# A graph and expert layer: a third of the destination nodes aggregated from gathered rows instead of the dense matrix

## The chip, the cores and the metric

One core of one Trainium2 chip. The time is that of one execution on the device in microseconds; three runs of the kernel before have a median of 1139.7 us. Times below are from one profiled execution, in which every instruction has a start and a duration. TensorE is PE (PEld its weight loads), VectorE DVE, ScalarE ACT, GpSimd POOL, and SyncE, which issues most transfers, SP.

## The reference

A graph layer of two convolutions over 3125 nodes of 256 features and 53125 edges sorted by destination, and then a layer of eight experts. All in f32.

```python
def _hconv(x, src, dst, ew, w1, b1, w2, b2, g, b):
    h = jax.nn.relu(x @ w1 + b1)
    msg = ew[:, None] * h[src]
    agg = jax.ops.segment_sum(msg, dst, num_segments=x.shape[0])
    h = agg @ w2 + b2
    return jax.nn.relu(_bn(h, g, b))        # _bn: batch norm over the nodes
...
x1 = x + relu(_bn(_hconv(relu(_bn(_hconv(layernorm(x), ...))), ...)) + layernorm(x))
out = x1 + experts(layernorm(x1))           # top 1 of 8 experts, 490 places each
```

Each node has one edge from itself and 50000 more edges are drawn at random (25000 in both directions), so a node has 17 incoming edges in the mean. The destinations are in order, so the edges of neighbouring nodes lie beside each other.

## The kernel before

**Start.** `x` is loaded and normalized by rows, transposed, and multiplied by `w1` (`hidden_T`, L601) and, ahead of the sum over edges instead of behind it, by `w2` (`hidden_w2`, L615). DVE copies the products to `rows[:, t, 0:D]` (`hidden_rows`, L1056): tile t holds the hidden rows of nodes 128t to 128t+127. PE alternates two PSUM banks here and waits for the copy two before (`hw_out`).

**Edge lists.** The nodes are taken in 625 groups of five (`PER`). The list of a group is a slot of 128 places. PE counts where each group starts (`count_before`, L670: 128x128 weights times one column of ones), POOL gathers the edges of each group by indirect DMA (L483, L490: 128 groups to a wave, five waves), DVE splits the source into tile and place in the tile and zeroes weights of other groups' edges (`slots_prepared`, L1077 to L1083), and PE and ACT turn the lists around into `slotT`, one column a group. `all_counted` sums the edges that found a place. If any did not (`late > 0`), a slow path adds them; every engine branches on that number, and PE waits for it (`late_ready`) before the first aggregation.

**Matrix and aggregation.** The sum over edges is a dense product with a 3125 x 3200 matrix, built in blocks of destination nodes: 120, seven times 400, and 205 nodes (`QB` counts quads of 20 nodes). For a quad (four groups) DVE writes four one-hot matrices of the edge's place in its tile (L1103) and four of tile and node with the weight (L1105), PE multiplies them (`quad`, L628, four products of 128x128 by 125 columns), and ACT copies the result into block b's matrix `A[b % 2]` (`quad_copy`, L872). An f32 product is two instructions of PE, each with a weight load. `aggregate` (L652) then takes for each block 25 tiles x 2 halves of the features, a step each: the weights are 128 features of a tile's rows, and the columns are the block's nodes. In layer 1 the quads of block b+1 are placed between the steps of block b (a quad each 2.1 steps), and the finished block is stored to HBM by SP (L404). Layer 2 builds nothing: it goes through the blocks backwards and SP loads the stored ones again in five pieces (L420). ACT copies each block's two halves out of PSUM (`z_copy`, L882).

**Normalization.** For each layer DVE takes statistics of each block and half as it is done (L1205), then ACT applies scale and offset in 18 chunks (two halves of nine blocks, L944) while DVE takes the next statistics; then a second normalization, in layer 1 by ACT (L946), in layer 2 by DVE with the residual `xres` and then ACT (L1248, L949). `xres` is loaded over the space of `A` when the last aggregation is done. Statistics, application and the residual go by the same chunks.

**Experts.** Transposition back (L744), gate, scatter of rows to the experts by POOL (L546), and the experts' products (L809, L824). The change does not touch them.

Each engine works through its own list in order; all orders are written out by hand, with semaphores between them.

## Time and profile before

| | before |
|---|---|
| median of three runs | 1139.7 us (1138.77 to 1141.99) |
| profiled execution, its time | 1138.33 us |
| its span, first to last instruction | 1136.6 us |
| mean granted clock of TensorE | 0.948 of 2.4 GHz |
| busy: PE, DVE, ACT, POOL | 1007.4, 548.1, 335.8, 101.6 us |

Busy time counts a stretch once if several instructions overlap in it. PE's instructions do overlap, so the mean duration of one is more than the distance from one start to the next. The granted clock of a stretch is a mean: 1.00 is 2.4 GHz throughout, 0.50 is 1.2 GHz.

### The profile page before, as it was taken

How to read it: one execution, taken by the hardware profiler on the slowest of the kernel's cores; microseconds unless marked ns; L12 is line 12 of the kernel's file. 1: busy time of each engine (PE TensorE's matmuls, PEld its weight loads, DVE VectorE, ACT ScalarE, POOL GpSimd, SP SyncE). 2: the span in 40 equal slices, each digit the busy share in tenths (PEclk: the TensorE clock that was granted, in tenths of full speed). 3: DMA queues.
4: the chain of work that ended last, by engine and by line, in shares of the span. 5: the costliest groups of instructions: out<-in, count | busy, mean ns of one | idle time of the engine just before them, and what ended most of it. 6: DMA issues, size and time to landing. Idle time of an engine off the chain costs nothing.

```text
span 1136.6 us, 12768 instructions
## 1 busy us (share of the span) xinstructions
PE 1007.4 (89%) x4847; PEld 736.7 (65%) x4847; DVE 548.1 (48%) x1394; ACT 335.8 (30%) x577; POOL 101.6 (9%) x111
## 2 busy tenths in 40 slices
PE   4899999999999999938999999999927419999994
PEld 3578777777777776734775555555624219999994
DVE  4569976666767674141200000000068706887884
ACT  2543222222222221145100000000065206775671
POOL 2400000000000000000000000000000541232332
PEclk9999999999999999977999999999966859999997
DMA  5122505133250505200065444431033454445510
GB/s 162 37 116 93 218 1 218 68 150 136 83 210 9 218 1 218 93 2 1 1 251 201 167 146 144 151 124 32 1 117 113 112 208 133 129 134 170 192 62 7
DMA packets 43915, 131.54 MB, mean 116 GB/s; under 512 B 4552, under 2 KB 29327, under 8 KB 42445
## 3 DMA queue, kind: packets, MB, share of 16 engines
q1 hardware_dynamic: 38604, 119.94, 29.2%
q0 software_dynamic: 4176, 9.72, 2.8%
q10 hardware_dynamic: 1072, 1.05, 0.3%
q8 instruction: 40, 0.66, 0.2%
q14 instruction: 23, 0.18, 0.1%
HBM read 67.39 MB, written 65.67 MB: 117 GB/s over the span
## 4 chain that ended last, share of the span: by engine, by line
PE 86%; DVE 6%; ACT 3%; issue 2%; POOL 1%; DMA 1%; POOLq 0%; DVEq 0%; SPq 0%; ACTq 0%
PE bank L652 46%; PE bank L628 13%; PE bank L824 8%; PE bank L809 8%; PE bank L615 4%; PE bank L601 4%; ACT X L944 1%; POOL expert_rows L546 1%; PE bank L585 1%; ACT X L946 1%; DVE bst L1205 1%; DVE X L1248 1%; DVE st L1034 1%; PE bank L670 1%; PE bank L796 1%
## 5 line engine op out<-in xcount | busy, mean ns | idle before, releaser
L652 PE MATMUL bank<-A,rows 128*128 128x400 f32 (+2 forms) x1800 | 553.0, 457 | 1.2 <-ACT A L872 0.7
L652 PEld LDWEIGHTS bank<-A,rows 128*128 128x128 f32 x1800 | 314.8, 190 | 167.6 <-DVE rows L1056 0.9
L628 PEld LDWEIGHTS bank<-work 128*128 128x128 f32 x1250 | 162.4, 191 | 42.5 <-DVE work L1105 4.1
L872 ACT COPY A<-bank 128x500 f32<-128x500 f32 (+1 forms) x157 | 90.2, 574 | 297.4 <-PE bank L628 297.4
L1205 DVE BATCH_NORM_STATS2 bst<-X 128x6 f32<-128x400 f32 (+2 forms) x72 | 34.9, 515 | 293.0 <-ACT X L882 287.8
L1105 DVE TENSOR_SCALAR work<-iota_f,work 128x125 f32<-128x125 f32 x625 | 172.2, 338 | 0.0
L628 PE MATMUL bank<-work 128*128 128x125 f32 x1250 | 166.6, 276 | 0.8 <-DVE work L1105 0.4
L1103 DVE TENSOR_TENSOR work<-iota_f,work 128x512 f32<-128x512 f32 (+1 forms) x157 | 107.6, 686 | 110.2 <-PE bank L628 110.0
L546 POOL DMA_INDIRECT expert_rows<-rows,slot_i x25 | 26.8, 1072 | 851.5 <-DVE slot_i L1340 844.5
L882 ACT ACTIVATE X<-bank,cols 128x400 f32<-128x400 f32 (+2 forms) x36 | 18.8, 551 | 279.3 <-PE bank L652 278.7
L824 PE MATMUL bank<-w2h,hidh 128*128 128x256 f32 x256 | 73.0, 285 | 0.0
L824 PE MATMUL bank<-w2h,hidl 128*128 128x256 f32 x256 | 72.4, 283 | 0.0
L824 PE MATMUL bank<-w2l,hidh 128*128 128x256 f32 x256 | 72.4, 283 | 0.0
L601 PE MATMUL bank<-X,wc 128*128 128x512 f32 (+1 forms) x112 | 51.0, 602 | 23.2 <-ACT X L946 21.1
L1416 DVE TENSOR_TENSOR hidl<-work,hidh 128x490 fp32r<-128x490 f32 x64 | 43.8, 688 | 25.6 <-ACT hidh L999 24.9
L809 PE MATMUL bank<-inh,w1h 128*128 128x490 f32 x128 | 50.2, 392 | 2.0 <-issue 2.0
L996 ACT ACTIVATE work<-bank,cols 128x490 f32<-128x490 f32 x64 | 42.6, 665 | 30.1 <-PE bank L809 29.8
L601 PEld LDWEIGHTS bank<-X,wc 128*128 128x128 f32 x112 | 21.8, 211 | 45.2 <-issue 41.9
L809 PE MATMUL bank<-inl,w1h 128*128 128x490 f32 x128 | 50.0, 391 | 0.0
L809 PE MATMUL bank<-inh,w1l 128*128 128x490 f32 x128 | 49.9, 390 | 0.0
L824 PEld LDWEIGHTS bank<-w2h,hidl 128*128 128x128 f32 x256 | 49.1, 192 | 0.0
L824 PEld LDWEIGHTS bank<-w2h,hidh 128*128 128x128 f32 x256 | 49.1, 192 | 0.0
(160 smaller groups left out, 814.2 us busy)
## 6 DMA issues: line engine op xcount, KB each, us to landing
adj<-A SPq DMA_DIRECT2D x7, 5000.0 KB, 13.6
A<-adj SPq DMA_DIRECT2D x30, 1000.0 KB, 4.8
work<-in_L_ffn_w SPq DMA_DIRECT2D x16, 1024.0 KB, 8.8
expert_rows<-fill SPq DMA_DIRECT2D x32, 257.0 KB, 14.8
rows<-expert_rows SPq DMA_DIRECT2D x8, 516.0 KB, 3.9
rows<-expert_rows SPq DMA_DIRECT2D x8, 512.0 KB, 6.2
xn_rows<-X SPq DMA_DIRECT2D x1, 3200.0 KB, 10.9
xres<-xn_rows SPq DMA_DIRECT2D x1, 3200.0 KB, 11.6
```

The costliest lines, as they stand in the source:

```text
L601: mm = nc.tensor.matmul(bank[H_BANK + fo][:, 0:w], wc[:, l, 0, h, fo * P:(fo + 1) * P], X[:, h, a:a + w], start=(h == 0), stop=(h == H - 1))
L615: mm = nc.tensor.matmul(bank[HW_BANK + j % 2][:, i * D:(i + 1) * D], hT[:, k % 2, h, c:c + P], wc[:, l, 1, h, :], start=(h == 0), stop=(h ...
L628: mm = nc.tensor.matmul(bank[Q_BANKS[q % len(Q_BANKS)]][:, i * MC:(i + 1) * MC], hotR[:, r, :], valR[:, r, :], start=True, stop=True)
L652: mm = nc.tensor.matmul(bank[2 * (m % 2) + fo][:, 0:w], rows[:, hi, fo * P:(fo + 1) * P], A[b % 2][:, hi * w:(hi + 1) * w], start=(hi == 0 ...
L809: mm = nc.tensor.matmul(bank[2 + f % 4][:, 0:USED], a[:, h, f * P:(f + 1) * P], b[:, h, :], start=(n == 0), stop=(n == 3 * H - 1))
L824: mm = nc.tensor.matmul(bank[6 + s // 2][:, (s % 2) * D:(s % 2 + 1) * D], a[:, f, s * P:(s + 1) * P], b[:, f, :], start=(n == 0), stop=(n ...
L872: nc.scalar.copy(A[b % 2][:, 0:TILES * w].rearrange("p (h w) -> p h w", w=w)[:, :, a:a + n * PER].rearrange("p h (g r) -> p h g r", r=PER) ...
L996: nc.scalar.activation(hidf[:, f % 4, :], bank[2 + f % 4][:, 0:USED], ACT.Relu, bias=expert_bias(i, k, f)).then_inc(hidf_done, 1)
L1103: nc.vector.tensor_tensor(hotR[:, r:r + n, :], io, lo, ALU.is_equal)
L1105: c = nc.vector.tensor_scalar(valR[:, r + i, :], iota_f[:, 0:MC], slotT[:, 1, g:g + 1], slotT[:, 2, g:g + 1], ALU.is_equal, ALU.mult)
L1205: return nc.vector.bn_stats(bst[:, fo, j, :], X[:, fo, START[j]:START[j + 1]])
L1416: nc.vector.tensor_tensor(hidl[:, f, 0:USED], hidf[:, f % 4, :], hidh[:, f, 0:USED].bitcast(F32), ALU.subtract).then_inc(hidl_done, 1)
```

## The change

Nodes 2105 to 3124 (`THIN` = 2105) leave the dense matrix. They form 85 groups of twelve (`FAT`, `FATS`), each with two slots of 128 edges. The 2105 others stay in 421 groups of five, and the blocks become 120, six times 280, and 305 nodes. For a fat group POOL gathers the 2 x 128 hidden rows of its edges' sources by indirect DMA from HBM into a ring of eight buffers `msgs` (`fat_rows`), and PE multiplies them with one-hot matrices of 12 columns that hold the weights (`fat_product`, four f32 products, one for each slot and half of the features). The products stand between the steps of `aggregate` from step 22 on, spread evenly over both layers' 400 steps (`fat_after`). Results of 17 groups (a bunch) gather in PSUM bank 5, and ACT copies them out (`fat_copy`) before the next bunch starts.

For this SP stores the hidden rows to HBM in five pieces in each layer; DVE makes all 170 one-hot matrices at once (`fat_hots`) ahead of the count of late edges; the preparation of the slots has two kinds of group (`slots_prepared` grows, `all_counted` shrinks); the five bunches are chunks of their own in statistics, normalization and residual, so there are 26 for 18; a quad comes each three steps (14 in 42); and the loads of `be2` and `xres` wait for the third variance (`bvar_ready`), as the slow path's buffers moved. Waits of the slow path are left out below.

```diff
-    GROUPS = N // PER
+    PER, FAT = 5, 12
+    FATS = 85
+    BUNCH = 17
+    BUNCHES = FATS // BUNCH
+    THIN = N - FATS * FAT
+    GROUPS = THIN // PER
+    SLOTS = GROUPS + 2 * FATS
+    MR = 8
-    QB = [6] + [20] * 7
+    QB = [6, 14, 14, 14, 14, 14, 14]
     QB.append(QUADS - sum(QB))
     NB = len(QB)
+    NZ = NB + BUNCHES
+    STEPS_Z = NB * TILES * H
+    LAG = 22
+    PACE = 42
+    def fat_after(step):
+        return max(0, min(FATS, (step + 1 - LAG) * FATS // (STEPS_Z - LAG - 6)))
...
 sync:
+            def store_hidden(l):
+                for a, b in XG:
+                    sp.wait_ge(hw_out, l * NP + -(-b // 2))
+                    sp.dma_start(hwt[:, a:b, :], rows[:, a:b, 0:D]).then_inc(hw_stored, 16)
+            store_hidden(0)
             sp.wait_ge(fill_ready, 2)
...
+            store_hidden(1)
             for b in range(NB - 3, -1, -1):
...
-                    sp.dma_start(be2[:, 0, :], b2[0:1, :].partition_broadcast(P)).then_inc(be2_in[0], 16)
             sp.wait_ge(pe_z, 2 * NB * H)
+            sp.wait_ge(bvar_ready, 3)
+            sp.dma_start(be2[:, 0, :], b2[0:1, :].partition_broadcast(P)).then_inc(be2_in[0], 16)
             sp.dma_start(xres[:, :, :].rearrange("p h n -> p (h n)"), xn_dram).then_inc(xres_in, 16)
...
 gpsimd:
+            pool.wait_ge(slot_ready, WAVES)
+            nc.gpsimd.tensor_copy(idx[:, :], slotT[:, 0, GROUPS:SLOTS]).then_inc(idx_ready, 1)
+            pool.wait_ge(idx_ready, 1)
             pool.wait_ge(late_ready, 1)
...
+            def fat_rows(l):
+                pool.wait_ge(hw_stored, 16 * len(XG) * (l + 1))
+                for c in range(2 * FATS):
+                    r = c % MR
+                    if c % 2 == 0 and (l or c >= MR):
+                        pool.wait_ge(fat_used, l * FATS + (c - MR) // 2 + 1)
+                    nc.gpsimd.indirect_dma_start(
+                        out=msgs[:, r, :], out_offset=None, in_=hw_dram,
+                        in_offset=bass.IndirectOffsetOnAxis(ap=idx[:, c:c + 1], axis=0),
+                    ).then_inc(got[r], 16)
             for l in range(2):
+                fat_rows(l)
...
 tensor, aggregate():
+                            for g in range(fat_after(n * TILES * H + step - 1), fat_after(n * TILES * H + step)):
+                                fat_product(l, g)
-                            while left and (step + 1) * QB[b + 1] > (QB[b + 1] - left) * 42 + 42:
+                            while left and (step + 1) * QB[b + 1] > (QB[b + 1] - left + 1) * PACE:
...
+            def fat_product(l, g):
+                u, j = divmod(g, BUNCH)
...
+                if j == 0 and (l or u):
+                    pe.wait_ge(fat_out, (l * BUNCHES + u) * H)
+                for k in range(2):
+                    c = 2 * g + k
+                    pe.wait_ge(got[c % MR], 16 * (l * len(range(c % MR, 2 * FATS, MR)) + c // MR + 1))
+                for fo in range(H):
+                    for k in range(2):
+                        c = 2 * g + k
+                        mm = nc.tensor.matmul(bank[EDGE_BANK][:, (fo * BUNCH + j) * FAT:(fo * BUNCH + j + 1) * FAT],
+                                              msgs[:, c % MR, fo * P:(fo + 1) * P], fatS[:, c, :], start=(k == 0), stop=(k == 1))
+                mm.then_inc(fat_used, 1)
...
 scalar:
+            def fat_copy(l, u):
+                act.wait_ge(fat_used, l * FATS + (u + 1) * BUNCH)
+                for fo in range(H):
+                    nc.scalar.activation(X[:, fo, START[NB + u]:START[NB + u + 1]],
+                                         bank[EDGE_BANK][:, fo * BUNCH * FAT:(fo + 1) * BUNCH * FAT], ACT.Identity,
+                                         bias=vec(l, B2, fo)).then_inc(fat_out, 1)
...
-                    for n in range(NB * H):
+                    for n in range(NZ * H):
...
 vector, slots_prepared() now (each over [P, waves, P]):
+                nc.vector.tensor_tensor(m, io, each_edge(sh_f, v0, v1), ALU.is_ge)
+                then(nc.vector.tensor_scalar(hi, s_src[:, v0:v1, :], 1.0 / P, (P - 1) / 2.0 / P, ALU.mult, ALU.subtract))
+                then(nc.vector.tensor_tensor(r, s_dst[:, v0:v1, :], each_edge(gnode, v0, v1), ALU.subtract))
+                nc.vector.tensor_scalar(hi, hi, ROUND, ROUND, ALU.add, ALU.subtract)
+                then(nc.vector.tensor_tensor(ok, r, each_edge(nodes_in, v0, v1), ALU.is_lt))
...
+                nc.vector.tensor_tensor(key, key, r, ALU.add).then_inc(prep_ready, v1 - v0)
...
+            def fat_hots():
+                dve.wait_ge(slot_ready, WAVES)
+                n = 2 * FATS
+                io = iota_f[:, 0:FAT].rearrange("p (o e) -> p o e", o=1).broadcast_to([P, n, FAT])
+                at, w = (slotT[:, k, GROUPS:SLOTS].rearrange("p (g o) -> p g o", o=1).broadcast_to([P, n, FAT]) for k in (1, 2))
+                then(nc.vector.tensor_tensor(fatS[:, :, :], io, at, ALU.is_equal))
+                nc.vector.tensor_tensor(fatS[:, :, :], fatS[:, :, :], w, ALU.mult).then_inc(fat_ready, 1)
...
+            fat_hots()
             dve.wait_ge(pe_total, 1)
             nc.vector.tensor_scalar(late_i[:, :], bank[EDGE_BANK][0:1, 3 * P:3 * P + 1], -1.0, float(E), ALU.mult, ALU.add).then_inc(late_ready, 1)
```

## Rows read from the trace of the kernel before

**Rows 1.** Page: busy time by engine, and the chain's lines by share.
```profile
PE 1007.4 (89%) x4847; PEld 736.7 (65%) x4847; DVE 548.1 (48%) x1394; ACT 335.8 (30%) x577; POOL 101.6 (9%) x111
...
PE bank L652 46%; PE bank L628 13%; PE bank L824 8%; PE bank L809 8%; PE bank L615 4%; PE bank L601 4%; ACT X L944 1%; POOL expert_rows L546 1%; PE bank L585 1%; ACT X L946 1%; DVE bst L1205 1%; DVE X L1248 1%; DVE st L1034 1%; PE bank L670 1%; PE bank L796 1%
```

**Rows 2.** Chain in order of time: start us, us, what.
```profile
498.96 10.33 ACT X L944 x18
...
564.77 263.66 PE bank L652 x898
...
844.56 8.93 DVE X L1248 x18
```

**Rows 3.** Timeline 87.3 to 89.6: start us, us, engine, line, operation, idle before.
```profile
87.80 0.14 DVE L1161 TENSOR_SCALAR late_i<-bank 1x1 int32<-1x1 f32 x1
...
89.30 0.48 PE L652 MATMUL bank<-A,rows 128*128 128x120 f32 x2 [0.67 <-ACT A L872]
```

**Rows 4.** Timeline 485 to 530, the end of the first aggregation.
```profile
484.69 8.32 PE L652 MATMUL bank<-A,rows 128*128 128x205 f32 x47
```

**Rows 5.** Timeline of PE, 124 to 131, layer 1.
```profile
126.05 1.05 PE L628 MATMUL bank<-work 128*128 128x125 f32 x8
126.94 1.51 PE L652 MATMUL bank<-A,rows 128*128 128x400 f32 x4
```

**Rows 6.** Timeline 826 to 872, the end of the second aggregation.
```profile
825.80 2.84 PE L652 MATMUL bank<-A,rows 128*128 128x120 f32 x24
...
828.68 0.32 SPq L427 DMA_DIRECT2D xres<-xn_rows  x1
```

**Rows 7.** Stretches: busy PE, PEld, DVE, ACT, POOL, granted clock, DMA share, GB/s.
```profile
88.60:122.50 33.90, 32.39 (x248) 29.06 (x248) 33.59 (x104) 11.51 (x20) 0.00 (x0) 1.00 0.21 78
...
886.00:888.00 2.00, 1.18 (x10) 0.84 (x9) 1.86 (x8) 0.59 (x1) 0.00 (x0) 1.00 0.00 0
899.00:901.00 2.00, 1.18 (x4) 0.93 (x4) 1.46 (x6) 0.00 (x0) 1.58 (x2) 0.50 1.00 165
883.00:896.00 13.00, 10.39 (x51) 4.40 (x51) 7.48 (x28) 2.79 (x6) 3.95 (x4) 1.00 0.16 61
```

**Rows 8.** Line 670: ns min/median/max, first and last start us, forms.
```profile
L670 PEld LDWEIGHTS bank<-ones,A x40: 333/333/337, 12.1 to 20.4; 128*128 128x128 f32 x40
```

**Rows 9.** Line 753, weight loads, the same columns.
```profile
L753 PEld LDWEIGHTS bank<-X,ones x4: 192/262/333, 886.6 to 900.3; 128*128 128x128 f32 x4
```

**Rows 10.** Timeline of POOL, two stretches.
```profile
45.44 0.94 POOL L490 DMA_INDIRECT A<-in_edge_weight,off_i  x1 [0.30 <-issue]
...
906.33 2.46 POOL L546 DMA_INDIRECT expert_rows<-rows,slot_i  x1 [0.30 <-issue]
```

**Rows 11.** Transfers: line 546's time to landing; issues with KB and us to landing.
```profile
DMA to landing us min/median/max: 2.4/3.7/6.9
...
expert_rows<-fill SPq DMA_DIRECT2D x32, 257.0 KB, 14.8
...
xres<-xn_rows SPq DMA_DIRECT2D x1, 3200.0 KB, 11.6
```

**Rows 12.** Timeline of DVE, 905 to 912.
```profile
905.65 2.29 DVE L1357 TENSOR_TENSOR w1l<-work,w1h 128x2048 fp32r<-128x2048 f32 x1 [0.62 <-ACT w1h L973]
907.86 2.29 DVE L1359 TENSOR_TENSOR w2l<-work,w2h 128x2048 fp32r<-128x2048 f32 x1
```

**Rows 13.** Timeline of DVE, 28 to 88.
```profile
54.37 0.69 DVE L1056 COPY rows<-bank 128x512 f32<-128x512 f32 x1
...
57.29 0.68 DVE L1056 COPY rows<-bank 128x512 f32<-128x512 f32 x1
```

**Rows 14.** Timeline of PE, 47 to 72.
```profile
60.43 1.89 PE L615 MATMUL bank<-wc,work 128*128 128x256 f32 x8
```

**Rows 15.** Groups by form: engine, operation, shapes xcount, then busy us and mean ns.
```profile
L944 ACT ACTIVATE X<-X,bof,bsc 128x400 f32<-128x400 f32 x28 | 17.3, 706 | 0.0
...
L944 ACT ACTIVATE X<-X,bof,bsc 128x120 f32<-128x120 f32 x4 | 1.7, 479 | 1.6 <-DVE bof L1241 1.6
```

More of the change, by code:

```diff
@@ L85, in gnn_moe_program @@
         lasts = sb("lasts", [P, LCOLS])
-        gnode_i = sb("gnode_i", [P, WAVES], I32)
-        gnode = sb("gnode", [P, WAVES])
+        col_i = sb("col_i", [P, WAVES], I32)
+        col, fat, half, gnode, nodes_in, lostep, keystep, tmp_c, sh_f, want = (
+            sb(f"col{i}", [P, WAVES]) for i in range(10))
         s_f = sb("s_f", [P, WAVES])
@@ L264, in gnn_moe_program @@
         f_added = sem("f_added")
+        fat_ready = sem("fat_ready")
+        idx_ready = sem("idx_ready")
+        got = [sem(f"got{r}") for r in range(MR)]
+        fat_used = sem("fat_used")
+        fat_out = sem("fat_out")
         pe_z = sem("pe_z")
@@ L339, in block_of, with bunches_in, fat_quads @@
             return next(b for b in range(NB) if QSTART[b] <= q < QSTART[b + 1])
+        def bunches_in(n):
+            first, end = (fat_after(k * TILES * H - 1) // BUNCH for k in (n, n + 1))
+            return range(first, end)
+        def fat_quads(u, b):
+            end = next(s for s in range(TILES * H) if fat_after(b * TILES * H + s) >= (u + 1) * BUNCH)
+            return sum(PACE * (i + 1) // QB[b + 1] < end for i in range(QB[b + 1])) if b + 1 < NB else 0
         PIECES = [(k * HI, (k + 1) * HI) for k in range(LOADS)]
@@ L570, in _ @@
         def _(pe):
-            pe.wait_ge(consts, 6)
+            pe.wait_ge(consts, 8)
             def rows_to_T(n, j):
@@ L924, in _ @@
                     for q in range(QSTART[b + 1], QSTART[b + 2]):
+                        for u in bunches_in(b):
+                            if fat_quads(u, b) == q - QSTART[b + 1]:
+                                fat_copy(0, u)
                         quad_copy(q)
@@ L927, in _ @@
                             z_copy(0, b - 1)
+                    for u in bunches_in(b):
+                        if fat_quads(u, b) == QB[b + 1]:
+                            fat_copy(0, u)
             z_copy(0, NB - 2)
+            for u in bunches_in(NB - 1):
+                fat_copy(0, u)
             z_copy(0, NB - 1)
@@ L934, in _ @@
                     for n in range(NB):
+                        for u in bunches_in(n):
+                            fat_copy(1, u)
                         z_copy(1, n)
@@ L1197, in over_added, with stats @@
                         dve.wait_ge(f_added, c * TILES + i + (l * TILES * F2 + 1))
-                for n in range(NB * H):
-                    c = stats(n, ORDER[l])
+                for n in range(NZ * H):
+                    c = stats(*divmod(n, H))
                 f_then(c)
-            def stats(n, order):
-                j, fo = divmod(n, H)
-                j = order[j]
+            def stats(j, fo):
                 return nc.vector.bn_stats(bst[:, fo, j, :], X[:, fo, START[j]:START[j + 1]])
             def z_stats(l, n):
-                dve.wait_ge(z_out, l * NB * H + n + 1)
-                return stats(n, ORDER[l])
+                for u in bunches_in(n):
+                    dve.wait_ge(fat_out, (l * BUNCHES + u + 1) * H)
+                    for fo in range(H):
+                        stats(NB + u, fo)
+                for fo in range(H):
+                    dve.wait_ge(z_out, (l * NB + n) * H + fo + 1)
+                    c = stats(ORDER[l][n], fo)
+                return c
             for b in range(1, NB):
@@ L1214, in _ @@
                 if b >= 2:
-                    for k in range(H):
-                        z_stats(0, (b - 2) * H + k)
+                    z_stats(0, b - 2)
             for l in range(2):
@@ L1221, in _ @@
                 for k in range(2):
-                    for n in range(0 if k or l else (NB - 2) * H, NB * H):
-                        if k:
-                            dve.wait_ge(y_out, l * NB * H + n + 1)
-                            c = stats(n, ORDER[0])
-                        else:
+                    if k:
+                        for n in range(NZ * H):
+                            dve.wait_ge(y_out, l * NZ * H + n + 1)
+                            c = stats(*divmod(n, H))
+                    else:
+                        for n in range(0 if l else NB - 2, NB):
                             c = z_stats(l, n)
@@ L1244, in _ @@
             dve.wait_ge(xres_in, 16)
-            for n in range(NB * H):
+            for n in range(NZ * H):
                 j, fo = divmod(n, H)
```

128 lines of the change are left out of this document (80 added, 48 removed).

## The prediction

> **What bounds the kernel now.** I read the page first: TensorE (PE) is busy for 89% of the span and carries nearly all of the chain that ended last; the dense products of line 652 alone are 46% of that chain and the building of the matrix, line 628, is 13% [rows 1]. Both lie in the two aggregations. The chain in order of time shows the second one as a single unbroken piece of 263.66 us [rows 2]: nothing else sets its length. The first one starts at 89.30 [rows 3] and ends at 493.01 [rows 4], so it lasts 403.7 us. So this part is a matter of how many instructions PE gets and what each costs.
>
> The durations in the trace overlap, so I take starts. Eight matrix-building products (a quad, 125 columns each) go from 126.05 to 126.94, 0.111 us each [rows 5]. In the block of 120 columns, 24 products take 2.84 us, less one tail of 0.275: 0.1115 us each [rows 6]. 120 and 125 columns cost the same, so this is no price per column; it is that of the weight load which goes with every product. In the block of 205 columns it is 0.1735 (8.32 us for 47, less a tail of 0.34) [rows 4]. The rest of the 263.66 us is 700 instructions of 400 columns: (263.66 - 17.35 - 11.15) / 700 = 0.336 us, or 0.84 ns a column [rows 2, 4, 6]. Wide products pay by column, narrow ones pay 0.1115 us whatever their width.
>
> **What it removes.** The 1020 nodes of the fat groups leave the dense blocks. A layer then has six blocks of 280 columns (100 instructions each, 0.235 us), one of 305 (0.256) and one of 120 (0.1115): 141.1 + 25.6 + 11.2 = 178 us for 264, so 86 us less in each layer. Of 625 groups 204 are no longer built; at two instructions of 0.1115 us each that is 45.5 us, all in layer one. Block 0 of that layer is held by VectorE (DVE) today: it is busy for 33.59 of 33.9 us there while PE has 32.39 [rows 7], since 20 quads at about 1.62 us of DVE are more than the 11.2 + 20 x 0.89 = 29 us of PE. With 14 quads PE becomes the slower one, and about 3 us of stall go.
>
> **What it adds on PE.** 85 fat products a layer, each four f32 products of 12 columns, that is eight instructions: 680 a layer. No product of 12 columns in f32 is in the trace at the upper clock. The nearest is line 670, one column against 128x128 weights: 40 of them start from 12.1 to 20.4, 0.213 us each, with loads of 333 ns [rows 8]. The same load took 192 ns at 886.6 and 333 ns at 900.3 [rows 9], where the granted clock was 1.00 and 0.50 [rows 7]. So line 670 ran at 1.2 GHz, though the profile has no reading of less than 1.00 that early. At 2.4 GHz its price halves to 0.1065. The bounds are 0.1065 and, if the clock explains nothing, 0.213; I take 0.1115, the price of the same load inside the aggregation, where the granted clock is 1.00 [rows 6, 7]. 680 x 0.1115 = 76 us a layer. The exchange is thus 86 for 76: the dense matrix alone gives only 10 us a layer, and most of the gain is in the groups not built.
>
> **The gathers.** Each product needs two rows-gathers on GpSimd (POOL), 170 a layer, eight buffers. Gathers of the same form take 0.94 us and wait 0.30 before each, 1.25 apart [rows 10], so 170 take 212 us; the layers will last about 345 and 254 us, so a gather may cost up to 2.0 us in layer one and 1.49 in layer two before POOL bounds. In layer two a product comes every 4.4 steps, 4.4 x 0.47 + 0.89 = 2.96 us; POOL needs 2.5. A buffer is refilled four products ahead, so a gather has about 4 x 2.96 - 0.9 - 1.25 = 9.7 us to land; POOL's transfers landed in 2.4 to 6.9 us [rows 11]. Between ends as far as 0 and 8 us I take 1 us of stall in layer two, as the median of 3.7 is near the free end, and none in layer one, where a product comes every 4 us. Behind the gathers on POOL stand only the scatters of the experts, hundreds of us later. The five stores of hidden rows a layer go on the SP queue ahead of the matrix stores, which wait for later work anyway; the first product comes 22 steps in (about 11 us in either layer), which covers the last store, one issue and one landing (some 8 us).
>
> Line 1357 speaks against this: while DVE ran its 2.29 us instructions, a gather took 2.46 us instead of 0.94 [rows 10, 12], as if it waited for the end of the DVE instruction. In layer one DVE is half busy, but with instructions of 0.25 and 0.6 us, so I add at most 0.3 us to a gather: 1.55, under 2.0. The Trainium skill (SBUF — State Buffer, "SBUF: two separate sides") says that VectorE and GpSimd share a port pair that is locked for a whole instruction, and that descriptors of GpSimd's DMAs can't be written while a two-port VectorE instruction holds it. The held-off gather agrees with it; what it would cost here if a gather had to wait out a whole quad is the second rival.
>
> **Smaller terms.** fat_hots puts two DVE operations of 2040 elements ahead of the count of late edges. Line 1357 prices 2048 elements at 2.29 us [rows 12], so 4.5 us together. PE waits for that count before it may aggregate: the count came at 87.80 and PE started at 89.30 [rows 3], so nearly all of it shows: 4.4 us. With PE idle that long the clock may fall (0 to 1.9 us more; I take 1). The slots' preparation grows from 7 to 12 DVE operations in two calls of 256 elements; from one copy of hidden rows at 54.37 to the next at 57.29, less 0.6 for the copy, seven took 2.3 us [rows 13], so +1.7 us each, less about 1.4 for the shorter count. The copy at 57.29 comes after both and ends some 3.4 us later, at 61.4 for 57.97, and PE's product at 60.43 [rows 14] waits for it: 1.3 us (0 to 4). The other setup operations run before the first node list has landed or beside POOL's gathers: nothing.
>
> The chunks of a normalization pass go from 18 to 26. A pass of ScalarE (ACT) takes 10.33 us [rows 2] for 6250 columns; by width, 706 against 479 ns for 280 columns more [rows 15], a column is 0.81 ns, so (10.33 - 5.06) / 18 = 0.29 us is fixed in each: 8 x 0.29 = 2.3 us for each of three passes (one after each aggregation, and line 946, which ACT finishes before it turns to layer two). The last pass is paced by DVE at 8.93 us [rows 2] with ACT close behind: 1.1 to 2.3, I take 2. With 0.2 for the longer aggregation of statistics it is 9.1 us (6 to 10). The load of xres now waits for the third variance, about 2 us later; it took 11.6 us [rows 11] from 828.68 [rows 6], so it lands near 843 where its reader starts at 846.9: hidden by ACT's pass, and each us beyond those 4 would count in full.
>
> **The sum.** Layer one: -86 - 45.5 + 76 - 3 = -58.5. Layer two: -86 + 76 + 1 = -9. Start: 4.4 + 1 + 1.3 = +6.7. Passes: +9.1. Together -51.7, on the profiled execution's 1138.3: 1086.6. That execution was 1.4 us under the median of the three runs (1139.7), so I forecast 1088 us as a median. Its own range: -6.8 if a narrow product costs 0.1065, -6.7 from the other low ends, +12 from the high ones (layer two's stall of 8 the largest): 1075 to 1100.
>
> **The rivals.**
> First, the gathers land late in part: bursts of matrix stores and loads share the DMA engines, and a fill behind such a store took 14.8 us [rows 11], though on the same queue, which the gathers are not. With landings a little over the 9.7 us, PE waits 0.2 to 0.4 us a product: 1102 to 1130. Nothing in POOL's own landings speaks for it.
> Second, and on the other side, POOL is held off by DVE through layer one: if each gather had to wait out a quad (1.62 us) it would cost 2.87, 170 of them 488 us instead of 345, and the kernel 1231. It decides above 2.0 us a gather and is slower than before from (345 + 52) / 170 = 2.33. For it speaks the one held-off gather; against it that this gather ended at 908.79, while the next long DVE instruction had run since 907.86 [rows 12], so one boundary between two was enough, and the 0.94 us for those beside DVE's short operations [rows 10].
> Third, the narrow product: at line 670's 0.213 us without regard to the clock, 1360 of them are 290 us instead of 152: 1226. The same follows if the mix of narrow and wide work lets the clock fall to 1.2 GHz over 138 us worth of work; from 52 us worth of it the gain is gone. Against it, the clock stayed at 1.00 in a stretch with PE busy for 10.39 of 13 us in small pieces [rows 7]; the new mix is busy throughout, 70% of it wide.
> Fourth, all landings as slow as that fill, 14.8 us: a product every 17/4 = 4.25 us, layer two 360 us: near 1200.
> That the groups' overflow path runs is no rival: counted from the reference's draw, the fullest group of twelve has 228 edges for 256 places, that of five 114 for 128.
>
> **How the numbers follow.** The forecast (1075 to 1100) 0.72; partly late gathers (1102 to 1130) 0.12; DVE holding POOL 0.03, narrow product or clock 0.05, slow landings 0.04, all slower; below 1075 or a mix that comes out even, 0.04, half of it even. So faster 0.86, same 0.02, slower 0.12. Three runs differ by 0.3%, about what can be told from no change. The range takes the forecast's low end with 3 us to spare and the first rival: 1072 to 1130.
>
> **What would show it.** Line 652 near 178 us a layer with pieces of 0.235 us; fat products 0.9 us each, 76 us a layer, with little idle before them and no release by a gather's DMA; 397 groups built beside them; gathers 1.25 us apart in layer two when POOL isn't waiting for fat_used, under 1.6 in layer one; the first aggregation starting near 94 us; granted clock 1.00 in both; passes of about 12.6 us. I am wrong if PE's idle time is released by the gathers, if narrow products start more than 0.12 us apart, or if the granted clock falls inside an aggregation.

## The result, and the profile after

The changed kernel takes 1093.3 us (median of four runs, 1089.1 to 1093.5) against 1140.9 (1138.8 to 1142.7) on the same chip: a ratio of 0.9576, 95% interval 0.9561 to 0.9591, or 47.6 us less. Its profiled execution is the run of 1089.1 us, with a span of 1086.9 (before: 1136.6), so the traces explain 49.7 us. The forecast of 1088 is 5.3 us under the median; its sum for a profiled execution, 1086.6, is 2.5 under that one. The 4 us by which the median lies above the profiled run have no trace and stay open; two of the other three runs list a lower mean granted clock, 0.935 for its 0.939, the third 0.938. One execution of all those below, of the kernel without products in the last block, took 4139 us, for a reason that no trace shows; it is left out of that kernel's figures.

The page of the changed kernel: busy time, PE's granted clock in 40 slices, the chain by line, and two groups, the gathers (L569) and the fat products (L748), with busy time, mean ns and the idle time before them. They answer to [rows 1]. In the chain L718 are the dense products, L694 the building of the matrix.

```profile
PE 941.7 (87%) x5599; PEld 808.8 (74%) x5599; DVE 481.7 (44%) x1211; ACT 317.8 (29%) x574; POOL 432.0 (40%) x454
...
PEclk9998999999999999689999999999659669999997
...
PE bank L718 33%; PE bank L748 12%; PE bank L694 9%; PE bank L912 8%; PE bank L897 8%; PE bank L681 4%; PE bank L667 4%; ACT X L1049 2%; DMA msgs<-hidden_rows,idx 1%; ACT X L1051 1%; POOL msgs L569 1%; POOL expert_rows L612 1%; DVE X L1393 1%; DVE st L1139 1%; PE bank L757 1%
...
L569 POOL DMA_INDIRECT msgs<-hidden_rows,idx x340 | 329.4, 969 | 353.6 <-PE bank L748 193.5
...
L748 PE MATMUL bank<-fatS,msgs 128*128 128x12 f32 x1360 | 164.4, 250 | 1.7 <-DMA msgs<-hidden_rows,idx 1.7
```

The dense products fell from 46% of the chain to 33, the building from 13 to 9, and fat products took 12. Of POOL's idle time 193.5 us are waits for PE to free a buffer; PE waited for POOL's gathers for 1.7 us in all. The granted clock is 0.6 in the slice from 761 to 788, in which layer two ends.

The chain of the changed kernel in order of time (start us, us, what), which answers to [rows 2 to 4]:

```profile
90.61 2.20 DVE fatS L1208
...
92.84 2.28 DVE fatS L1209
...
95.19 1.62 issue
96.81 2.03 PE bank L718 x8
98.84 1.81 PE bank L694 x8
...
403.15 10.63 DMA msgs<-hidden_rows,idx
...
444.52 0.54 issue
...
447.20 12.56 ACT X L1049 x26
...
766.25 2.83 DMA msgs<-hidden_rows,idx
...
780.26 12.56 ACT X L1049 x26
```

PE's first dense product of layer one starts at 96.81 (before 89.30), layer one ends at 443.35 (493.01), layer two runs from 517.67 to 776.83 (564.77 to 828.65). The first sixteen instructions of layer one take 0.23 to 0.25 us each: PE had been idle for 5.45 us, and the granted clock was 0.50 until 100.6. By stage, beside the prediction's terms (us):

| stage | before | after | difference | predicted |
|---|---|---|---|---|
| start | 89.3 | 96.8 | +7.5 | +6.7 |
| layer one | 403.7 | 346.5 | -57.2 | -58.5 |
| between the layers | 71.8 | 74.3 | +2.5 | +4.7 |
| layer two | 263.9 | 259.2 | -4.7 | -9 |
| behind layer two | 307.9 | 310.1 | +2.1 | +4.4 |
| sum | 1136.6 | 1086.9 | -49.7 | -51.7 |

The prices show in PE's timeline of layer two (start us, us, line; the durations overlap, so starts count):

```profile
571.93 2.13 PE L718 MATMUL bank<-A,rows 128*128 128x280 f32 x8
573.90 0.96 PE L748 MATMUL bank<-fatS,msgs 128*128 128x12 f32 x8
574.71 2.60 PE L718 MATMUL bank<-A,rows 128*128 128x280 f32 x10
577.15 0.96 PE L748 MATMUL bank<-fatS,msgs 128*128 128x12 f32 x8
```

Eight dense instructions and a fat product take 574.71 - 571.93 = 2.78 us. Ten and a product take 577.15 - 573.90 = 3.25, so two more cost 0.47, one 0.235, and the eight instructions of a product 2.78 - 8 x 0.235 = 0.90, or 0.112 each: the prediction's 0.235 and 0.1115.

The gathers' lines for layer one, then layer two (ns min/median/max; then the time to landing):

```profile
L569 POOL DMA_INDIRECT msgs<-hidden_rows,idx x170: 940/946/1362, 97.4 to 429.4; - x170
...
DMA to landing us min/median/max: 2.7/3.1/11.4
...
L569 POOL DMA_INDIRECT msgs<-hidden_rows,idx x170: 940/944/955, 522.2 to 768.8; - x170
...
DMA to landing us min/median/max: 2.7/2.8/7.4
```

In layer two, where DVE is nearly idle, a gather takes 0.94 to 0.96 us; in layer one the longest is 1.36. The slowest landing of layer one took nearly four times the median.

### The profile page after: what moved, and what is told of

Read it like the earlier page. It is cut to its first block, busy times and chain, and to the rows that moved or that the text cites. A ratio compares the mean times of both kernels' runs of the same rounds, so it can differ in the third digit from the quotient of the medians.

```text
span 1086.9 us, 14552 instructions
## 1 busy us (share of the span) xinstructions
PE 941.7 (87%) x5599; PEld 808.8 (74%) x5599; DVE 481.7 (44%) x1211; ACT 317.8 (29%) x574; POOL 432.0 (40%) x454
## 4 chain that ended last, share of the span: by engine, by line
PE 81%; DVE 7%; ACT 5%; issue 2%; DMA 2%; POOL 2%; POOLq 0%; SPq 0%; ACTq 0%; DVEq 0%
PE bank L718 33%; PE bank L748 12%; PE bank L694 9%; PE bank L912 8%; PE bank L897 8%; PE bank L681 4%; PE bank L667 4%; ACT X L1049 2%; DMA msgs<-hidden_rows,idx 1%; ACT X L1051 1%; POOL msgs L569 1%; POOL expert_rows L612 1%; DVE X L1393 1%; DVE st L1139 1%; PE bank L757 1%
## 5 line engine op out<-in xcount | busy, mean ns | idle before, releaser
L569 POOL DMA_INDIRECT msgs<-hidden_rows,idx x340 | 329.4, 969 | 353.6 <-PE bank L748 193.5
L718 PE MATMUL bank<-A,rows 128*128 128x280 f32 (+2 forms) x1600 | 412.8, 397 | 6.0 <-issue 5.5
L718 PEld LDWEIGHTS bank<-A,rows 128*128 128x128 f32 x1600 | 277.2, 193 | 54.3 <-issue 5.6
L748 PEld LDWEIGHTS bank<-fatS,msgs 128*128 128x128 f32 x1360 | 178.2, 193 | 17.6 <-issue 3.2
L1344 DVE BATCH_NORM_STATS2 bst<-X 128x6 f32<-128x280 f32 (+3 forms) x104 | 40.6, 407 | 302.8 <-ACT X L970 151.1
L748 PE MATMUL bank<-fatS,msgs 128*128 128x12 f32 x1360 | 164.4, 250 | 1.7 <-DMA msgs<-hidden_rows,idx 1.7
L960 ACT COPY A<-bank 128x500 f32<-128x500 f32 x106 | 60.9, 575 | 248.8 <-PE bank L694 248.8
L1221 DVE TENSOR_TENSOR work<-iota_f,work 128x512 f32<-128x512 f32 x106 | 73.3, 692 | 122.7 <-PE bank L694 121.0
L1223 DVE TENSOR_SCALAR work<-iota_f,work 128x125 f32<-128x125 f32 x421 | 116.4, 348 | 0.0
L694 PE MATMUL bank<-work 128*128 128x125 f32 x842 | 114.1, 279 | 0.0
L694 PEld LDWEIGHTS bank<-work 128*128 128x128 f32 x842 | 108.4, 193 | 6.0
```

Of the source, the lines that this page charges most:

```text
L569: nc.gpsimd.indirect_dma_start(out=msgs[:, r, :], out_offset=None, in_=hw_dram, in_offset=bass.IndirectOffsetOnAxis(ap=idx[:, c:c + 1], ax ...
L694: mm = nc.tensor.matmul(bank[Q_BANKS[q % len(Q_BANKS)]][:, i * MC:(i + 1) * MC], hotR[:, r, :], valR[:, r, :], start=True, stop=True)
L718: mm = nc.tensor.matmul(bank[2 * (m % 2) + fo][:, 0:w], rows[:, hi, fo * P:(fo + 1) * P], A[b % 2][:, hi * w:(hi + 1) * w], start=(hi == 0 ...
L748: mm = nc.tensor.matmul(bank[EDGE_BANK][:, (fo * BUNCH + j) * FAT:(fo * BUNCH + j + 1) * FAT], msgs[:, c % MR, fo * P:(fo + 1) * P], fatS[ ...
L960: nc.scalar.copy(A[b % 2][:, 0:TILES * w].rearrange("p (h w) -> p h w", w=w)[:, :, a:a + n * PER].rearrange("p h (g r) -> p h g r", r=PER) ...
L1221: nc.vector.tensor_tensor(hotR[:, r:r + n, :], io, lo, ALU.is_equal)
```

## The experiments

Twelve kernels were run, each beside the kernel before; times are medians, ratios are to the kernel before, and stages come from each one's profiled execution. Three questions stood: whether the prices are right, where layer two's gain went, and what the gathers cost.

**Prices: wide columns.** Each fat product takes 96 columns of the one-hot operands in place of 12.

```diff
-  mm = nc.tensor.matmul(bank[EDGE_BANK][:, (fo * BUNCH + j) * FAT:(fo * BUNCH + j + 1) * FAT],
-        msgs[:, c % MR, fo * P:(fo + 1) * P], fatS[:, c, :], start=(k == 0), stop=(k == 1))
+  mm = nc.tensor.matmul(bank[EDGE_BANK][:, (fo * BUNCH + j) * FAT:(fo * BUNCH + j) * FAT + 96],
+        msgs[:, c % MR, fo * P:(fo + 1) * P],
+        fatS[:, min(c, 2 * FATS - 8):min(c, 2 * FATS - 8) + 8, :].rearrange("p g e -> p (g e)"), start=(k == 0), stop=(k == 1))
```

> The fat products take 96 columns instead of 12 (the seven following one-hot matrices as well, so the output is wrong); weight loads, gathers and instructions are the same. Theory (a narrow product costs its weight load, 0.1115 us, whatever its width): 96 columns are 0.080 us by 0.84 ns a column, under the load, so nothing changes: product still 0.89 us, 1089 to 1094 us. Rival (columns are paid for): 1360 x 84 columns x 0.84 ns = 96 us more, about 1189 us. Third idea, on the clock, which fell 7 us before the end of layer two in the changed kernel: if 12-column products let it fall, wide ones keep it at 1.00 to the end, 3 to 4 us less, 1086 to 1091; if the two short stalls there did it, it falls as before.

Measured: 1090.2 us, 0.9554 (0.9535 to 0.9574), layers of 347.2 and 257.3. Eight times the columns cost nothing: the price is that of the instruction with its weight load.

**Prices: half the products.** Each fat product does one half of the features, four instructions in place of eight; all gathers stay.

```diff
-                for fo in range(H):
+                for fo in range(1):
```

> Only the first half of the features of each fat product (two f32 products instead of four; both halves of the output take that result, so it is wrong); all gathers stay. Theory (PE bound, gathers hidden): layer one 38 us shorter, about 308; layer two would be 216 on PE but 170 gathers at 1.25 and a start of 9 us make 222, so 222 to 228: kernel 1018 to 1026 us. Rival (the gathers already share the bound in layer two): layer two stays above 245 and the kernel above 1040 us.

Measured: 1029.1 us, 0.9023 (0.8989 to 0.9057), layers of 318.7 and 225.1. Layer two fell by 34.1 where 340 x 0.1115 = 37.9 was expected. It lost 1.7 us in waits for gathers, and its clock fell 13.6 us before its end (6.8 us lost), together 8.5, 4.1 more than the changed kernel lost there; with these it is 38.2. The price holds, but layer one is 11 us above the theory's 308 and the kernel 3 above its 1026: PE now waited 6.5 us for gathers there too, for which the products had been the cover, and behind the longest of these waits (4.1 us) the granted clock was 0.50 for 6.8 us.

**The gain in groups not built.** The kernel before, with 130 of its 625 groups not built.

```diff
                 for i, g in enumerate(quad_groups(q)):
+                    if i == 0 and QSTART[2] <= q < QUADS - 1:
+                        continue
```

> The kernel before with one suspected gain alone: from block 1 of the building on, each quad of five-node groups leaves out the first of its four groups, 130 groups and 260 instructions of TensorE less; the dense matrix, VectorE's and ScalarE's work stay whole, and the values that the left-out groups would have put into the matrix are stale (so the aggregates differ). My theory, that most of the gain is in groups not built at 0.1115 us an instruction: layer one 29.0 us shorter (403.7 to about 375), layer two unchanged at 263.9, the kernel near 1111.7. Rival, that building is hidden or bounded by VectorE's quads (about 1.62 us of VectorE each) and the gain came from the narrower dense blocks: layer one shorter by under 10, the kernel above 1130.

Measured: 1109.2 us, 0.9723 (0.9710 to 0.9735); layer one 374.7, layer two 263.9. Layer one is 29.0 us shorter, as 260 instructions at 0.1115 say, with VectorE and ScalarE doing all that they did. The rival falls.

**No gathers.** POOL's gathers and PE's waits for them go; the products multiply a constant.

```diff
-                fat_rows(l)
...
-                for k in range(2):
-                    c = 2 * g + k
-                    pe.wait_ge(got[c % MR], 16 * (l * len(range(c % MR, 2 * FATS, MR)) + c // MR + 1))
```

> No gathers: the buffers are filled with a constant once, and the fat products don't wait (wrong output); products and stores of the hidden rows stay. Theory (the gathers are hidden but for one late landing of 0.9 us in layer one and 0.8 us in the last block of layer two): 1 to 5 us less than the changed kernel, the 5 if the fall of the clock at the end of layer two goes with the stalls: 1086 to 1092 us. Rival (gathers cost through VectorE, DMA queues or waits spread over the layers): 12 us less or more, under 1081 us.

Measured: 1086.1 us, 0.9525 (0.9508 to 0.9543); layer one 347.1, layer two 254.6. The gathers cost 4.6 us in layer two and some 1 us in layer one. That one doesn't show in 347.1 against 346.5, as each kernel starts the layer at 0.50, for 7.4 us here and 3.8 in the changed kernel; less half of that it is 343.4 here and 344.6 there, 0.9 of it a wait for a gather. The stretches show what these are (us; busy PE, PEld, DVE, ACT, POOL with counts; granted clock; DMA share; GB/s). The changed kernel, its last block of 120 columns:

```profile
752.00:765.00 13.00, 13.00 (x119) 13.00 (x118) 0.26 (x1) 0.00 (x0) 9.43 (x10) 1.00 0.35 102
765.00:769.50 4.50, 3.71 (x31) 3.40 (x31) 0.00 (x0) 0.00 (x0) 3.58 (x4) 1.00 0.37 105
770.00:776.50 6.50, 6.50 (x32) 6.50 (x31) 0.65 (x2) 0.81 (x3) 0.00 (x0) 0.50 0.08 23
```

Without gathers:

```profile
760.00:772.00 12.00, 12.00 (x110) 12.00 (x110) 0.00 (x0) 0.68 (x2) 0.00 (x0) 1.00 0.01 3
```

And with 96 columns:

```profile
765.00:776.00 11.00, 9.01 (x76) 8.55 (x76) 0.11 (x1) 0.75 (x2) 4.73 (x6) 1.00 0.26 75
```

In the changed kernel PE waits twice, 0.23 and 0.56 us, and from 769.7 the granted clock is 0.50 (1.2 GHz) until layer two ends at 776.8: 32 instructions in 6.5 us, 0.2 each. Half of those 7.1 us are lost, 3.55, and with the 0.8 of waits that is 4.35 of the 4.6. The same products without waits keep the clock, in the changed kernel too up to 765, with rows that were gathered; the wide ones keep it with 2 us of waits. The fall came again in each of the four other kernels below or above that have products of 12 columns and waits in the last block (half the products, pieces, both cuts of a hundred groups).

**No products in the last block.** Products end with the seventh block.

```diff
-        return max(0, min(FATS, (step + 1 - LAG) * FATS // (STEPS_Z - LAG - 6)))
+        return max(0, min(FATS, (step + 1 - LAG) * FATS // (STEPS_Z - LAG - 52)))
```

> The changed kernel with the 85 products of a layer spread over its first seven blocks (one every 7.7 dense instructions in place of 8.75), none in the last block of 120 columns. Theory: the 4.6 us that layer two took beyond its work on TensorE (254.6 without gathers against 259.2) came from the last block, where a product came every 1.8 us and GpSimd needs 2.5 for its two gathers, and from the clock that fell right after those stalls. Then layer two takes 255 to 256, with no stall in its last 12 us and the granted clock at 1.00 to its end; layer one as before within 1 us; the kernel 3 to 5 us faster than the changed one, 1088 to 1090. Rival: the closer spacing (2.70 us a product against GpSimd's 2.5) brings waits all through layer two, and as much is lost as gained: layer two 258 to 262.

Measured: 1091.5 us, 0.9562 (0.9550 to 0.9575), not to be told from the changed kernel, though layer two did what was expected: 254.5, with the clock at 1.00 to its end.

```profile
760.00:773.00 13.00, 13.00 (x110) 12.67 (x109) 1.35 (x4) 1.54 (x4) 0.00 (x0) 1.00 0.00 1
```

Layer one got 1.5 longer (a wait of 1.9 on a gather), and the stage behind layer two 2.8 longer, 312.9. That part is the clock again. It fell anyway once layer two was over, at 777.5 where the changed kernel's had fallen at 769.7, and but for 3.4 us it stayed there until 821.8, for 817.4, although the next stage's work came 3 us earlier. The products that follow the last pass, PE's timeline of the changed kernel:

```profile
819.64 1.47 PE L651 MATMUL bank<-ident,rows 128*128 128x128 f32 x12
```

and of this one:

```profile
817.17 3.84 PE L651 MATMUL bank<-ident,rows 128*128 128x128 f32 x16
```

Here 0.24 us each, there 0.12: sixteen of them are 1.9 of the 2.8 us. Of the 4.7 us gained in layer two, 2.8 were given back behind it and 1.5 in layer one.

**The one-hot matrices in five pieces.** They are built among the quads of layer one in place of ahead of the late count.

```diff
+                if j == 0 and l == 0:
+                    pe.wait_ge(fat_ready, u + 1)
...
-            fat_hots()
             dve.wait_ge(pe_total, 1)
...
                     quad(q)
+                    u, odd = divmod(q - QSTART[1] - 4, 8)
+                    if not odd and 0 <= u < BUNCHES:
+                        fat_hots(u)
```

> The one-hot matrices of the fat groups are made in five pieces among the quads of layer one instead of all at once ahead of the count of late edges. Theory (PE waits for that count, so VectorE's 4.6 us ahead of it show in full): aggregation one starts at 92 instead of 96.8, layer one keeps its 346 us, kernel 1084 to 1089 us. Rival (VectorE bounds the first block anyway, so the 4.6 us come back as a stall in it): layer one 349 or more, kernel 1088 to 1093 us.

Measured: 1089.5 us, 0.9550 (0.9531 to 0.9569). PE starts at 92.2, 4.6 us earlier, but layer one takes 349.4, 2.9 more: waits of 1.8 us on gathers, one of them with the clock at 0.50 for 3.4 us behind it, and 1.1 us of waits for VectorE in the first block. The rival's figures hold; its stall is only the last of these.

**Both.** Pieces and early end together.

> The same early spread, with the one-hot operands of the fat groups built in five pieces among the quads rather than ahead of the count of late edges. If the two effects are independent and layer one's 2.9 us longer in the pieces run was chance of landings, the start gives 4.6 us and the end of layer two 4: 1083 to 1086. Rival: VectorE's 0.45 us pieces and the closer spacing make late products in layer one again, layer one 349 to 352 and the kernel 1087 to 1091.

Measured: 1087.1 us, 0.9535 (0.9515 to 0.9554); layers of 349.8 and 254.5. The interval lies below that of the changed kernel. It is above the 1083 to 1086 of the first theory, as the rival had it, because layer one's 3 us came again: 1.1 us of waits for VectorE in the same place, and 2.0 on gathers, the longest at 131 where it had been at 411. So the waits come back, but not at the same gather.

**A hundred fat groups.** One size changed; the matrix buffers are 282 columns wide for 305 (this in all the runs below).

```diff
-    FATS = 85
-    BUNCH = 17
+    FATS = 100
+    BUNCH = 20
```

> The changed kernel with one size changed: 100 fat groups rather than 85 (1200 nodes; five bunches of 20; a block of 125 columns where one of 305 was; 385 five-node groups rather than 421). By the prices of the prediction a layer has 15 products more (15 x 0.89 = 13.4 us), 100 instructions at 0.112 rather than 0.256 (14.4 less), and layer one 36 groups less to build (8.0 less): TensorE's work falls by 9 in layer one and 1 in layer two. GpSimd then needs 200 x 1.25 = 250 us of layer two's 253. Theory: layer one near 338, layer two 258 to 263 with waits for gathers in its first and last block, the kernel 1083 to 1088. Rival: GpSimd bounds both layers, with layer one no shorter than 345 and layer two above 265: 1095 or more.

Measured: 1133.5 us, 0.9940 (0.9917 to 0.9963): 40 us slower than 85 groups, and nearly all of the gain is gone. Layers of 363.0 and 278.9. The rival's size is right, but its reason is not: PE waited 6.3 and 3.1 us for gathers. The rest is in the granted clock. Two stretches of layer one's block of 125 columns:

```profile
420.00:424.00 4.00, 2.23 (x21) 2.07 (x20) 0.00 (x0) 0.00 (x0) 3.09 (x4) 1.00 1.01 291
425.00:460.00 35.00, 35.00 (x166) 35.00 (x165) 0.72 (x2) 0.89 (x3) 13.19 (x14) 0.50 0.23 65
```

A wait of 1.8 us, then 0.50 to the end of the layer, 166 instructions in 35 us, with PE busy all the time. Layer two's first block, the same 125 columns, had 1.4 us of wait and 27.3 us at 0.50; its last 16 us too.

**A hundred without gathers.** As above, on the 100-group kernel.

> The 100-group kernel without its gathers and the waits for them (the fat products multiply a constant, so the output of the 1200 nodes isn't theirs). The 100-group kernel took 363.0 and 278.9 us for its two layers, with the granted clock at 0.50 from 424.5 to the end of layer one (its block of 125 columns) and for 27.3 us of layer two's first block, which is that same block. Theory: narrow dense and narrow fat products alone don't lower the clock, it takes a stall among them (2.2 and 1.8 us in layer one, 1.4 in layer two): without gathers the clock stays at 1.00 in both layers, layer one 337 to 339, layer two 253 to 254, the kernel 1076 to 1079. Rival: the narrow mix alone lowers it: the clock falls in the 125-column block again, layer one above 355, layer two above 268, the kernel above 1105.

Measured: 1081.1 us, 0.9472 (0.9456 to 0.9489); layers of 336.6 and 253.4. The same block, with a constant in place of the gathered rows:

```profile
414.00:435.00 21.00, 21.00 (x191) 21.00 (x190) 0.18 (x1) 0.81 (x2) 0.00 (x0) 1.00 0.15 41
```

191 instructions in 21 us. Narrow products alone don't lower the clock. The kernel is 2 us above the theory's 1079; both layers are as it said.

**A hundred, cut evenly.** No narrow block but the first.

```diff
-    QB = [6, 14, 14, 14, 14, 14, 14]
+    QB = [6, 13, 13, 13, 13, 13, 13]
```

> The 100-group kernel with all its gathers, and its five-node nodes cut evenly: seven blocks of 260 columns (the last 245) in place of six of 280 and one of 125. The same instructions and columns on TensorE, the same gathers; no block is narrow but the first of 120. Theory: the 42 us by which 100 groups were slower than 85 came from the clock in the narrow block: layer one 338 to 341, layer two 258 to 264 (GpSimd's 2.5 us a product against 2.5, and stalls in the last block), the kernel 1084 to 1092. Rival: it came from GpSimd, which has no slack with 200 gathers: layer two above 270, the kernel above 1110.

Measured: 1103.3 us, 0.9680 (0.9660 to 0.9701); layers of 347.4 and 262.7. Layer one's last block, then layer two's:

```profile
412.00:446.00 34.00, 31.84 (x197) 29.37 (x196) 0.99 (x3) 1.16 (x3) 17.00 (x18) 1.00 0.49 168
766.00:771.00 5.00, 3.01 (x26) 2.70 (x24) 0.00 (x0) 0.00 (x0) 3.78 (x5) 1.00 0.38 107
773.00:785.00 12.00, 12.00 (x58) 12.00 (x58) 0.72 (x2) 0.81 (x2) 3.39 (x4) 0.50 0.19 56
```

A wait of 2.2 us in the block of 245 columns, and the clock stays; 2.0 us in the block of 120, and it is at 0.50 to the end. So 30 of the 40 us came from the narrow block, as the two stretches at 0.50 say by themselves: half of 35.8 and 27.3 us is 31.5. Both readings missed the kernel's time: PE's waits for gathers in layer one (7.5 us), and 6.8 us at 0.50 behind the longest of them (4.1 us), were more than I gave either.

**Ninety groups.** What the runs point to: wide blocks (280 and 245), early end, pieces. The edits of the last two are those above.

```diff
-    FATS = 85
-    BUNCH = 17
+    FATS = 90
+    BUNCH = 18
```

> What the runs point to together: 90 groups, cut so that the wide blocks stay wide (six of 280, one of 245), products ended before the last block, and the one-hot operands in five pieces among the quads. Against the run with early spread and pieces (1087.1): 12 groups less to build (2.7 us), 5 products more (4.5) and 100 instructions at 0.206 rather than 0.2565 (5.1 less): layer one 3.3 us and layer two 0.6 shorter, the kernel 1082 to 1085. Rival: the closer spacing (2.6 us a product against GpSimd's 2.5) gives it back in waits, and with stalls the clock falls: 1090 or more.

Measured: 1086.6 us, 0.9535 (0.9512 to 0.9559), the same as 85 groups with both edits; layers of 348.9 and 254.6. Against that kernel PE waited 2.2 us more for gathers in layer one, and the stage behind layer two took 315.2 for 311.5; the two ate the gain. The waits (us in total, times, longest):

```profile
PE bank L749 <- DMA msgs<-hidden_rows,idx: 4.2, 3, 2.8
```

The longest, in the chain:

```profile
121.86 9.34 DMA msgs<-hidden_rows,idx
```

That gather was issued at 121.86, when the store of a matrix block (3.5 MB, 121.67) had just been issued; four fills followed from 122.04.

**Ten buffers.** The same with gathers issued five products ahead.

```diff
-    MR = 8
+    MR = 10
```

> The 90-group kernel with ten buffers for gathered rows in place of eight, so that a gather is issued five products ahead rather than four (some 2.7 to 3.7 us earlier). The 90-group run took 348.9 us for layer one, about 5.5 more than TensorE's work, with waits of 2.8, 1.0 and 0.4 us on gathers that landed late beside a matrix store. Theory: the gathers' landing time is the whole of it, and the earlier issue covers it: waits in layer one under 1.5 us in sum, layer one 343.5 to 346, the kernel 1081 to 1084. Rival: a gather behind a matrix store ends when the store lets it, whenever it was issued: the waits stay, layer one 348 or more, the kernel 1085 to 1089.

Measured: 1083.4 us, 0.9492 (0.9475 to 0.9510); layers of 345.7 and 255.0. The same two views, the waits and the chain:

```profile
PE bank L749 <- DMA msgs<-hidden_rows,idx: 1.7, 1, 1.7
```

```profile
122.91 10.35 DMA msgs<-hidden_rows,idx
```

The gather lands as late as before, and PE waits less, because it was asked for longer before its use; 1.7 us stay. Of the kernels that leave nothing out this is the fastest, by the ratios 0.0084 or some 10 us faster than the change as made.

## Why the prediction was right or wrong, point by point

**What bounds it, and the exchange on PE.** Shown. Dense pieces of 280 columns cost 0.235 (as predicted), fat instructions 0.112 (0.1115), and leaving out groups gains 0.1115 an instruction to a tenth of a us (29.0 of 29.0). Layer one's -57.2 for -58.5 is this sum; it holds 1.9 us for the 3.8 at 0.50 at its start and a wait of 0.9, so the exchange itself gave -60.0. The row that decided the price, an equal cost at 120 and 125 columns [rows 5, 6], holds from 12 to 125. The Trainium skill (TensorE: Matmul & The Clock Gate, "LDWEIGHTS (loading the stationary operand)") gives a load as its columns over 1.2 in ns, so 107 ns by estimate for 128; the trace agrees within 5%, with 0.112 us from one start to the next.

**Layer two: the step that failed.** I wrote that a product comes every 2.96 us there, POOL needs 2.5, and took 1 us of stall. The 2.96 is the middle blocks' (2.78 and 3.25 in the trace, by eight or ten dense instructions); in the last block the same 8.75 instructions cost 0.112 each, so a product comes every 8.75 x 0.112 + 0.89 = 1.87, and POOL is the slower one. The chain shows it: up to the second wait it runs through POOL's gathers alone, eleven of them 1.25 us apart, and a landing.

```profile
752.53 0.94 POOL msgs L569
...
765.00 0.94 POOL msgs L569
...
766.25 2.83 DMA msgs<-hidden_rows,idx
```

The 1.87 could have been worked out from the rows shown. The waits were small, 0.8 us, but behind them the clock fell for 7.1 us: 3.55 more. So the term that was 1 measured 4.6 (259.2 less 254.6 without gathers); this, not the exchange, is the missing gain. It is also one of the signs that I had named for being wrong: the granted clock fell inside an aggregation. That the whole sum is only 2.0 us off is partly luck, as the stages between and behind the layers came 4.5 us under their terms and hid it.

**The third rival's clock half** was priced at 138 us worth of work at 1.2 GHz. It happened over 7 us at the end of layer two. The 85-group kernel was spared by its wide block at the end of layer one and the start of layer two: with 125 columns there the same mechanism cost some 30 us. The evidence that I held against it, a clock of 1.00 in a stretch busy for 10.39 of 13 us [rows 7], was of another mix and did not bear on it.

**Gathers.** POOL's price (0.94, 1.25 apart) is right. I wrote that nothing in POOL's own landings speaks for late ones: true of line 546's 2.4 to 6.9 us [rows 11], but those did not run beside the matrix stores, and a gather that did landed after 10.6 us, over the 9.7 that I had worked out for layer two. In the changed kernel that cost 0.9 us. With 90 and 100 groups and eight buffers such waits cost 4.2 to 7.5 in layer one. The first rival's mechanism is real; its size was not that of this kernel.

**POOL held off by DVE.** Held off, but not for a quad: mean 0.99 us in layer one, 1.36 at most, so 0.42 above the shortest, where I had added at most 0.3; with the 0.30 between two the longest is 1.66, where 2.33 would have been needed throughout. The trace shows what held them. In layer one 53 of the 170 gathers took more than 1 us. Each of these started while a DVE instruction of the building ran (36 in line 1221, 17 in line 1223), and each ended 0.81 to 0.83 us after the end of that one instruction, whatever was left of it. One of them:

```profile
98.44 0.68 DVE L1221 TENSOR_TENSOR work<-iota_f,work 128x512 f32<-128x512 f32 x1
98.69 1.25 POOL L569 DMA_INDIRECT msgs<-hidden_rows,idx  x1 [0.30 <-issue]
```

The Trainium skill (SBUF — State Buffer, "SBUF: two separate sides") has the shared port pair held for a whole instruction. The trace agrees, by the 0.81 to 0.83 us: it is the end of one instruction that counts, and the next one, which follows at once, held none of the 53 any longer.

**Start.** fat_hots was right: 2.20 and 2.28 us on the chain (4.5 predicted), and taking it away gave 4.6. The slots' preparation cost 2.1 for the 1.3, by the way that I had described: PE's product waits for the copy behind both preparations. The chain has the same two products around them, first before, then after:

```profile
44.79 3.44 PE bank L601 x8
...
62.76 3.44 PE bank L601 x8
```

```profile
45.40 3.44 PE bank L667 x8
...
62.34 0.61 DVE rows L1161
...
63.09 1.96 PE bank L681 x8
...
65.49 3.44 PE bank L667 x8
```

They are 17.97 us apart before and 20.09 after. In the run with fewer groups, whose start is the kernel before's, PE began at 92.2 too, but for other reasons: its first products took 5.65 us for 4.41, and the granted clock was 0.50 from 54.7 to 58.1, 1.7 us lost between the two products, which are 19.66 apart there. The 1 us for the clock was 1.9, and stands in layer one's row. The other 0.9 us of the 7.5 are 0.6 in what comes before the first of these products and 0.3 between the count and PE's start.

**Passes.** 12.56 us for 10.33 is the predicted 2.3 each. The stage between the layers still grew by only 2.5, because the engine's "issue" time ahead of the first aggregation of statistics, 3.05 us before, was 0.54 after (444.52 in the chain above): a gift that I didn't see. Before:

```profile
493.99 3.05 issue
```

The last pass, DVE's, grew by 1.0 (9.96 for 8.93) where I took 2. Behind layer two the growth was 2.1, but over these runs that stage takes 310.1 to 315.2, in the run without products in the last block by where the clock's low stretches fall, in the others of unshown cause, so its terms can't be read to better than that.

## What to carry to other kernels

Work out the pace of producer and consumer for each block, not for the layer: the narrowest block decides. Where narrow products (0.112 us each from 12 to 125 columns) run alone, a wait of a us can cost the clock until they end, so keep wide products among them or give their inputs more lead. What is saved in front of an idle stretch may be given back behind it; read the stage after, too.

## What the runs showed of the hardware that was not expected

- The granted clock fell to 0.50 where PE was busy without a gap, and stayed there for 36 us of narrow products, after one wait of 1.8 us; without the wait it stayed at 1.00 (0.21 against 0.11 us an instruction). In blocks of 245 to 305 columns waits of 0.9 to 2.8 us were followed by 3.4 us at 0.50 or by none, and the two of 4.1 us by 6.8.
- Products of 12 and of 96 columns cost the same time, but with 96 the clock held through waits of 0.3 to 1.3 us in the block where it fell with 12.
- A gather of 128 rows issued as a store of 3.5 to 3.8 MB began landed after 9.3 to 10.6 us, against a median of 2.8 to 3.1.
- Each of the 53 gathers that took more than 1 us in layer one ended 0.81 to 0.83 us after the end of the DVE instruction (0.34 or 0.69 us) that ran as it started, and no later for the DVE instructions behind that one.
